# An LSTM over windows inside a graph network: who rounds the inputs, how many gate buffers, and a loop written out

## What was changed

- `x_high` of the four steps for windows of one token (`EARLY` = 4) is still made by GpSimd; that of the 14 later steps is made by ScalarE, as a copy one step ahead, before the gates of the running step (or, where the input has just been written by the step before, after that step's tanh of the cell).
- Each slab has two sets of gate buffers, used by turns of the step's number. In the four early steps, ScalarE's tanh of the cell and VectorE's output of a turn come after the gates and cell of the next turn; `x_low` is made two steps ahead.
- TensorE makes the high*high and low*high recurrent products of gates 0 and 1 once `h_high` is there, and then those with `h_low`; VectorE announces `h_high` by itself.
- The loop of two passes is written out on all engines; `x_low` of the second pass's first two steps is made at the end of the first pass.
- Some semaphores are merged elsewhere, to make room for the new ones.

```diff
-        G = [slot(6 * p, 4) for p in range(2)]
+        G = [[slot(6 * p, 4), slot(12 + 4 * p, 4)] for p in range(2)]
...
+        EARLY = sum(1 for k, c, nb, w, t, last in steps if k == 1)
+
+        def split_early(n):
+            return EARLY <= n + 1 < NS and not late_input(n + 1)
+
+        def turn_of(n, p):
+            return (n, p - 1) if p else (n - 1, 1)
...
# TensorE
-            with pe.Fori(0, SLABS // 2) as i:
+            for i in range(SLABS // 2):
...
-                        if n == 0:
-                            pe.wait_ge(s["hs_ready"], nth(i, p, NS, -1, HS))
-                        pe.wait_ge(s["x_low_ready"], nth(i, p, NS, n))
+                        pe.wait_ge(s[f"x_low_ready{p}"], i * NS + (n + 1))
...
+                            def recur(g, high):
+                                wn, o = (k - 1) * 4 + g, bank[4 * p + g][:, cw]
+                                if high:
+                                    mm(o, Whh_high[:, wn, :], h_high[p][:, cw], start=False, stop=False)
+                                    mm(o, Whh_low[:, wn, :], h_high[p][:, cw], start=False, stop=False)
+                                else:
+                                    mm(o, Whh_high[:, wn, :], h_low[p][:, cw], start=False, stop=True).then_inc(s[f"gates_done{p}"], 1)
+
+                            pe.wait_ge(s["h_high_ready"], nth(i, p, NSL, late))
+                            recur(0, True)
+                            recur(1, True)
                             pe.wait_ge(s["h_low_ready"], nth(i, p, NSL, late))
-                            for g in gates[n]:
-                                wn, o = (k - 1) * 4 + g, bank[4 * p + g][:, cw]
-                                mm(o, Whh_high[:, wn, :], h_high[p][:, cw], start=False, stop=False)
-                                mm(o, Whh_high[:, wn, :], h_low[p][:, cw], start=False, stop=False)
-                                mm(o, Whh_low[:, wn, :], h_high[p][:, cw], start=False, stop=True).then_inc(s[f"gates_done{p}"], 1)
+                            recur(0, False)
+                            recur(1, False)
+                            for g in (2, 3):
+                                recur(g, True)
+                                recur(g, False)
...
# ScalarE
-            with act.Fori(0, SLABS // 2) as i:
-                for n, (k, c, nb, w, t, last) in enumerate(steps):
+            def squash_gates(i, p, n):
+                k, c, nb, w, t, last = steps[n]
+                if n >= 2 or i > 0:
+                    act.wait_ge(s["hs_ready"], nth(i, p, NS, n - 2, HS))
+                for g in gates[n]:
+                    act.wait_ge(s[f"gates_done{p}"], i * NG + (number[n, g] + 1))
+                    go(G[p][n % 2][:, g, 0:nb * w], bank[4 * p + g][:, 0:nb * w], ACT.Tanh if g == 2 else ACT.Sigmoid,
+                       bias=lbias[:, (k - 1) * 4 + g:(k - 1) * 4 + g + 1]).then_inc(s[f"acts_ready{p}"], 1)
+
+            def squash_cell(i, p, n):
+                k, c, nb, w, t, last = steps[n]
+                act.wait_ge(s["c_ready"], nth(i, p, NS, n))
+                go(G[p][n % 2][:, 2, 0:nb * w], cell[p][:, 0:nb * w], ACT.Tanh).then_inc(s["tc_ready"], 1)
+
+            def input_high(i, p, n):
+                act.wait_ge(s["hs_ready"], nth(i, p, NS, written_by[n], HS))
+                go(in_windows(x_high[p][n % 2], n), windows(i, p, n), ACT.Copy).then_inc(s[f"x_high_by_act{p}"], 1)
+
+            for i in range(SLABS // 2):
+                for n in range(NS):
                     for p in range(2):
...
+                        if split_early(n):
+                            input_high(i, p, n + 1)
+                        squash_gates(i, p, n)
+                        if n < EARLY and (n, p) != (0, 0):
+                            m, q = turn_of(n, p)
+                            squash_cell(i, q, m)
+                        if n >= EARLY or (n, p) == (EARLY - 1, 1):
+                            squash_cell(i, p, n)
+                            if n + 1 < NS and late_input(n + 1):
+                                input_high(i, p, n + 1)
...
# VectorE
+            def outputs(i, p, n):
...
+                    v.tensor_tensor(h_high[p][:, cw], G[p][n % 2][:, 3, cw], G[p][n % 2][:, 2, cw], ALU.mult).then_inc(s["h_high_ready"], 1)
+                    v.tensor_tensor(hst[p][:, cw], G[p][n % 2][:, 3, cw], G[p][n % 2][:, 2, cw], ALU.mult).then_inc(s["hs_ready"], 1)
...
-            with dve.Fori(0, SLABS // 2) as i:
+            for i in range(SLABS // 2):
                 late = 0
-                for p in range(2):
-                    input_low(i, p, 0)
+                if i == 0:
+                    for p in range(2):
+                        input_low(i, p, 0)
+                        input_low(i, p, 1)
...
-                        if n + 1 < NS and not late_input(n + 1):
+                        if split_early(n):
                             input_low(i, p, n + 1)
...
+                        if n < EARLY and (n, p) != (0, 0):
+                            m, q = turn_of(n, p)
+                            outputs(i, q, m)
+                            if m + 2 < EARLY:
+                                input_low(i, q, m + 2)
+                        if n >= EARLY or (n, p) == (EARLY - 1, 1):
+                            outputs(i, p, n)
+                            if n + 1 < NS and late_input(n + 1):
+                                input_low(i, p, n + 1)
+                        if n + 2 >= NS and i + 1 < SLABS // 2:
+                            input_low(i + 1, p, n + 2 - NS)
...
# GpSimd
-            with pool.Fori(0, SLABS // 2) as i:
-                for n in range(NS):
+            for i in range(SLABS // 2):
+                for n in range(EARLY):
                     for p in range(2):
-                        before = n - 1 if n == 0 or late_input(n) else n - 2
-                        hold(pool, "hs_ready", nth(i, p, NS, before, HS))
-                        g.tensor_copy(in_windows(x_high[p][n % 2], n), windows(i, p, n)).then_inc(s["x_high_ready"], 1)
+                        if n >= 2:
+                            pool.wait_ge(s[f"acts_ready{p}"], i * NG + (number[n - 2, 3] + 1))
+                        elif i > 0:
+                            pool.wait_ge(s[f"acts_ready{p}"], (i - 1) * NG + (number[NS - 2 + n, 3] + 1))
+                        g.tensor_copy(in_windows(x_high[p][n % 2], n), windows(i, p, n)).then_inc(s["x_high_by_pool"], 1)
```

More of the change, by code:

```diff
@@ L250, in program @@
         eoT = [tiles(20 + p) for p in range(2)]
-        names = """adj_loaded weights_loaded rows_loaded pool_step ident_ready ones_ready adj_turned adjT_ready
+        names = """adj_loaded weights_loaded rows_loaded pool_step ident_ready adj_turned adjT_ready
             weights_turned weights_ready rows_turned rows_ready trace_part
-            trace_spread squared scale_ready square_dve square_act vec_ready vec_done row_ready row_turned dots_ready dots_spread
+            trace_spread squared scale_ready square_dve square_act vec_ready vec_done row_ready dots_ready
             lam_ready prep_dve mask_ready hold_sem diag_ready diag_spread
@@ L263, in program @@
             gnn_tok u_ready gnn_agg h1_ready h_done
-            w_high_ready w_low_ready h_low_ready x_high_ready x_low_ready gates_done0 gates_done1 acts_ready0 acts_ready1 parts_ready c_ready tc_ready hs_ready
-            c_high_parts c_low_parts cn_high_ready cn_low_ready ag_low_ready ahat_step ahat_ready c_z c_z_turned
+            w_high_ready w_low_ready h_high_ready h_low_ready x_high_by_pool x_high_by_act0 x_high_by_act1 x_low_ready0 x_low_ready1 gates_done0 gates_done1 acts_ready0 acts_ready1 parts_ready c_ready tc_ready hs_ready
+            c_high_parts c_low_parts cn_high_ready cn_low_ready ag_low_ready ahat_ready c_z c_z_turned
             c_stats c_aggr c_var c_rstd c_normed c_turned c_x2 c_agg c_agF c_lin c_bn_stats
@@ L441, in _ @@
             tr(bank[5][:, 0:ncol], vecs[0:ncol, :], ident[0:ncol, 0:ncol])
-            pe.wait_ge(s["ones_ready"], 1)
             for b, place, first in ((6, slice(0, 512), 0), (7, slice(0, 512), 512), (5, slice(128, 512), 1024)):
@@ L507, in _ @@
                 ins = mm(bank[7][:, k:k + 1], yrow[0:1, k * P:(k + 1) * P], ones[0:1, 0:1], start=True, stop=True)
-            ins.then_inc(s["row_turned"], 1)
+            ins.then_inc(s["vec_done"], 1)
             pe.wait_ge(s["vec_ready"], 2)
@@ L513, in _ @@
             pe.wait_ge(s["dots_ready"], 1)
-            mm(bank[3][:, 0:2], ones[0:1, :], small[0:1, 16:18], start=True, stop=True).then_inc(s["dots_spread"], 1)
+            mm(bank[3][:, 0:2], ones[0:1, :], small[0:1, 16:18], start=True, stop=True).then_inc(s["vec_done"], 1)
             def x_agg(p, t):
@@ L670, in _ @@
                                 pe.wait_ge(s[f"acts_ready{p}"], i * NG + (number[users[-1], g] + 1))
+                            elif i > 0:
+                                pe.wait_ge(s[f"acts_ready{p}"], i * NG)
```

(70 more changed lines are left out.)

## The program it belongs to

```python
def step(carry, x_t):
    h, c = carry
    g = x_t @ Wih.T + h @ Whh.T + bias
    i, f, gg, o = jnp.split(g, 4, axis=-1)
    c = jax.nn.sigmoid(f) * c + jax.nn.sigmoid(i) * jnp.tanh(gg)
    h = jax.nn.sigmoid(o) * jnp.tanh(c)
    return ((h, c), None)
...
for p in range(1, MAX_SKIP + 1):
    nw = Tv // p
    wins = h[:, :nw * p, :].reshape(Bv * nw, p, Hd)
    last = _lstm_last(Wih[p - 1], Whh[p - 1], bih[p - 1], bhh[p - 1], wins)
    idx = jnp.arange(nw) * p + (p - 1)
    h = h.at[:, idx, :].set(last.reshape(Bv, nw, Hd))
```

## Where the time went without the edit

| | before |
|---|---|
| median of 3 runs (lowest to highest) | 1479.88 us (1479.54 to 1479.98) |
| profiled execution | 1480.31 us |
| its span | 1478.6 us |
| TensorE, VectorE, ScalarE, GpSimd busy in the span | 87%, 69%, 54%, 22% |
| the same from 900 to 950 us, inside the LSTM | 45.99, 45.11, 33.64, 11.49 us of 50 |
| first and last start of the LSTM's first input product (L672) | 869.4 and 1150.6 us |

### Its profile

The page is one execution under the profiler, slowest core; times in us unless marked ns, Lnnn a source line. Parts: engine busy times, 40 slices in busy tenths (PEclk is TensorE's granted clock), DMA queues, the critical chain, the costliest instruction groups (busy, mean ns, idle before and its releaser), DMA issues.

```text
span 1478.6 us, 25179 instructions
## 1 busy us (share of the span) xinstructions
PE 1279.8 (87%) x7907; PEld 925.3 (63%) x7907; DVE 1013.5 (69%) x2997; ACT 803.6 (54%) x1554; POOL 329.5 (22%) x417
## 2 busy tenths in 40 slices
PE   7985778999999999999998579988998599769997
PEld 3653566666676766666765247876786477337764
DVE  4552477677767677677665348987899789556775
ACT  1320567776777777776776247657665344532221
POOL 0000022222222222122121112221222244123441
PEclk9996899999999999999999789999999799889999
DMA  8001322222222222221120000000000000000001
GB/s 234 7 1 40 79 74 60 54 55 53 54 59 57 64 64 60 51 51 43 43 58 1 0 6 1 1 1 0 0 0 0 1 0 0 0 0 22 28 28 36
DMA packets 47530, 51.28 MB, mean 35 GB/s; under 512 B 9015, under 2 KB 27502, under 8 KB 47470
## 3 DMA queue, kind: packets, MB, share of 16 engines
q1 hardware_dynamic: 47470, 50.53, 13.0%
HBM read 12.74 MB, written 4.19 MB: 11 GB/s over the span
## 4 chain that ended last, share of the span: by engine, by line
PE 61%; DVE 16%; ACT 10%; issue 6%; POOL 3%; SPq 3%; DMA 1%; DVEq 0%; ACTq 0%; POOLq 0%
PE bank L432 10%; PE bank L649 7%; PE bank L475 5%; PE bank L557 4%; PE bank L522 3%; PE bank L537 3%; PE bank L766 3%; SPq L388 3%; PE bank L755 2%; PE bank L760 2%; PE bank L672 2%; PE bank L626 2%; PE bank L674 2%; PE bank L673 2%; ACT arena L886 2%
## 5 line engine op out<-in xcount | busy, mean ns | idle before, releaser
L432 PEld LDWEIGHTS bank<-ident,arena 128*128 128x128 f32 x1616 | 198.6, 146 | 147.1 <-issue 83.6
L432 PE MATMUL bank<-ident,arena 128*128 128x128 f32 x1616 | 246.7, 284 | 49.2 <-DVE arena L1069 12.3
L1115 DVE CUSTOM_DVE_ANT_0 arena<-bank,maskb 128x512 f32<-128x512 f32 x256 | 171.2, 684 | 104.8 <-PE bank L537 104.6
L833 ACT ACTIVATE arena<-arena,negmax 128x512 f32<-128x512 f32 x256 | 184.0, 719 | 61.1 <-DVE negmax L1115 60.7
L1381 POOL TENSOR_SCALAR vpe<-mv 128x4 f32<-128x4 f32 x112 | 28.1, 251 | 681.2 <-DVE mv L1079 597.3
L537 PE MATMUL bank<-Ks,Qs 128*128 128x512 f32 x256 | 141.4, 554 | 25.9 <-ACT arena L838 13.3
L886 ACT ACTIVATE arena<-bank,lbias 128x512 f32<-128x512 f32 (+1 forms) x252 | 148.0, 635 | 23.1 <-PE bank L683 15.2
L649 PE MATMUL bank<-adjT,arena 128*128 128x512 f32 x256 | 132.4, 618 | 14.3 <-DVE arena L1192 14.3
L672 PE MATMUL bank<-rounded,Qs 128*128 128x512 f32 (+1 forms) x252 | 98.5, 391 | 33.4 <-DVE ag L1199 33.1
L1421 POOL CAST rounded<-H 128x512 fp32r (+1 forms) x72 | 66.0, 923 | 238.4 <-DVE H L1224 127.6
L1383 POOL TENSOR_TENSOR rstd<-vpe,halves 128x4 f32<-128x4 f32 x112 | 116.4, 1040 | 9.4
(11 more groups left out here) (253 smaller groups left out, 2785.7 us busy)
## 6 DMA issues: line engine op xcount, KB each, us to landing
Qs<-q_high SPq DMA_DIRECT2D x128, 64.0 KB, 2.0
Ks<-k_high SPq DMA_DIRECT2D x128, 64.0 KB, 2.0
Qs<-q_low SPq DMA_DIRECT2D x128, 64.0 KB, 2.0
Ks<-k_low SPq DMA_DIRECT2D x128, 64.0 KB, 2.0
arena<-in_x SPq DMA_DIRECT2D x16, 256.0 KB, 2.7
out<-arena SPq DMA_DIRECT2D x16, 256.0 KB, 2.3
arena<-in_adj SPq DMA_DIRECT2D x1, 1024.0 KB, 5.4
W<-in_L_gnn_W SPq DMA_DIRECT2D x2, 128.0 KB, 2.2
```

Of the source, the lines that this page charges most:

```text
L432: ins = tr(dst[:, t * P:(t + 1) * P], src(t), ident[:])
L833: go(prob[n % 4], prob[n % 4], ACT.Exp, bias=negmax[p][:, n:n + 1], scale=-1.0, accum_out=sums[p][:, n:n + 1]).then_inc(s["probs_ready"], 1)
L1115: v.tensor_tensor_reduce(out=prob[n % 4], in0=bank[n % 4][:, :], in1=maskb[:, tasks[n][0], :], scale=1.0, scalar=3.0e38, op0=ALU.add, op1= ...
```

## A guess before measuring

TensorE was taken to pace the LSTM, about 290 us of the span; 5 us (seam), 3.5 us (one-token turns) and 6 us (VectorE freed) sum to 14.5 us, giving 1465 us, 1453 to 1475 eight times in ten.

## Timing with the edit

| | before | after |
|---|---|---|
| median (lowest to highest) | 1479.71 us (1477.28 to 1481.13), 6 runs | 1468.44 us (1464.03 to 1472.10), 6 runs |
| profiled execution, its span | 1480.31, 1478.6 us | 1466.63, 1464.9 us |

A forecast was written before the change was run, and what follows sets the result against it.

The forecast's parts named there:

- The turns: One-token windows, 16 turns: deferring the cell part makes ScalarE the limit, at most 0.22 us a turn, 3.5 us in all.
- The seam: Between the loop's two passes: written out, with second-pass inputs split early, nearly all the standing time goes; 5 us gained.
- VectorE freed of GpSimd's copies: The 56 later turns: VectorE's products shrink some 0.3 us a turn, 17 us; a third counted, 6 us.
- TensorE is mostly the limit there: The 56 later turns: TensorE mostly sets the pace, so only a third of VectorE's 17 us counts, 6 us.
- The strongest way to the other side: ScalarE's 56 copies, 35 us: two thirds ahead of awaited gates cost 23 us, ending near 1494 us; slower 0.09.
- The recurrent products begun early: LSTM recurrent products: no row shows TensorE waiting there, so beginning with the rounded part should bring little by itself.

## Afterwards

### Why the prediction was right, and where it was wrong

The total was forecast well, 1465 us (1453 to 1475) against 1468.44 us, and so was the place. That the sum came so near is partly luck, because its errors ran against each other: of its three terms one was too small, one nearly right but not for the reason given, and one came to nothing, and an order of products that was counted as "little" cost 3.0 us.

**The main cause.** The gain lies in the one-token steps and the seam between the two passes. With TensorE's clock at the start of the stage made equal (the trace of after had 1.5 us from a higher one), the LSTM fell from 290.14 to 277.85 us, and 11.15 of these 12.29 us are there. Two parts of the change made them. The first is postponing the cell: a turn fell from 2.90 to 2.25 us because ScalarE no longer waits for the cell, whose tanh comes after the next turn's gates. With that alone undone, turns take 2.59 us, these stretches are 4.8 us longer, and the program runs at 0.9975 of before (0.9959 to 0.9992), against 0.9923 for the whole (0.9905 to 0.9942). Put alone into the kernel before, it gives turns of 2.25 us, 7.4 us in these stretches, and 0.9955 (0.9932 to 0.9978). The second is making the second pass's remainders ahead: without it the changed kernel loses 6.1 us at the seam, TensorE standing for 4.5 us and then working at half clock (granted 0.50) for 6 us. Left out one at a time, the two come to 4.8 + 6.1 = 10.9 of the 11.15 us.

**The turns: too small.** The prediction took 0.22 us a turn, 3.5 us in all: what ScalarE's listed work, 2.05 us of gates and 0.63 us of tanh, left of a turn of 2.90 us. This is the step that failed. The turn came out at 2.25 us, and postponing was worth 4.8 us (undone in the changed kernel) to 7.4 us (alone in the kernel before). Half of the error is the row that was read: the 2.05 us are from the second turn after the seam, in which ScalarE was following TensorE. Its three gates began 0.67 to 0.69 us apart, each 0.03 to 0.10 us after the end of its last matmul. One turn later in the same trace they take 1.83 us, and the idle time before the tanh is 0.54 us, not 0.22:

```profile
1021.82 1.83 ACT L886 ACTIVATE arena<-bank,lbias 128x512 f32<-128x512 f32 x3
1024.19 0.63 ACT L889 ACTIVATE arena<-arena 128x512 f32<-128x512 f32 x1 [0.54 <-DVE arena L1211]
```

The other half is that durations were added. Consecutive instructions overlap, so that gates of 1.83 us and a tanh of 0.63 us hold ScalarE for 2.25 us, not 2.46. The Trainium skill, in "ScalarE: Activation LUTs", section "What ACT_TABLE_LOAD costs", says that back-to-back activations overlap by about 93 ns. The trace agrees: the gates of this row are listed with 0.67 to 0.69 us and start 0.57 us apart.

**The seam: right in place and nearly in size, but not by the loop.** It was priced at 5 us, for the written-out loop and the early split together. Leaving out the early split alone costs 6.1 us in the changed kernel; where the cell is not postponed, and as many gates stand ahead of the first tanh as before, the seam is 3.5 us shorter than before (2.91 and 6.37). The written-out loop did not shorten it: with the loop written out and the cell postponed, but nothing prepared, the seam took 8.87 us, or some 7.16 us without the second turn's gates. The table load of 1.28 us, gone there, was not on the path: before, ScalarE stood idle for another 1.55 us after it, until TensorE's first gate.

**VectorE freed of GpSimd's copies: no net gain.** The prediction counted a third of 17 us, 6 us. VectorE did lose 24.6 us of work, and the stretched cell product fell from 1101 to 688 ns. But with all copies of the later steps left out, whoever makes them, the LSTM took 263.62 us; with GpSimd making them 277.80 us; with ScalarE making them 276.35 us, or 277.85 us with the slower clock at the start. Either maker costs 14.2 us, of which a part may be TensorE's clock (granted 1.00 in the later steps with nobody rounding, 0.985 with either), and the timed ratios, 0.9931 with GpSimd and 0.9923 with ScalarE, agree. What failed is the step "TensorE is mostly the limit there": it is in most recurrent steps, 48 matmuls in some 11 us, but not in the first step of a window, where ScalarE's five instructions or VectorE's chain set the pace, nor at the one step that reads what the step before has just written.

**The strongest way to the other side** was that two thirds of ScalarE's 35 us of copies would be in the way. They took 44.8 us, and about a third of that, 14.2 us, was on the path. It did not end the other way because GpSimd's copies had cost as much.

**The recurrent products begun early: "little" had the wrong sign.** The prediction rightly read that TensorE never waits at them. With their former order put back the later steps are 3.0 us faster (one execution of each, at the same granted clock), because the first gate is then complete after three matmuls, not five, and ScalarE starts 0.46 us sooner.

**What stays open.** With GpSimd rounding, the later steps take 0.86 us more than before, although the new product order should cost 3.0 us: some 2 us of the later steps were gained by something that no run isolates. It is not the second set of gate buffers or the written-out loop by itself: the kernel with postponing alone has both, and its later steps take 234.76 us, as before. Part may be the clock, of which TensorE was granted 0.971 in the first pass's later steps before, and 0.986 with GpSimd rounding. That the first stretch's clock differs by chance is inferred from two kernels with the same instructions there, not tried by itself.

### What to carry to other kernels

Where two independent chains share an in-order engine, let the engine do the next turn's ready work before the part that waits for another engine; it needs a second buffer, and the next loop pass has to be prepared ahead or the seam takes a good part of the gain back. Price an engine from start to start, in a turn in which it waits for nobody, not by adding durations. Moving work from one helper engine to another is worth what its removal would be worth on the old one less what it costs on the new one; a run that leaves the work out altogether tells how much there is to win at all.

### What the runs showed of the hardware that was not expected

- ScalarE's instructions overlap: listed at 0.67 to 0.69 us, the gates start 0.57 us apart. In a long row without a pause the listed durations grow while the starts keep their distance: in the kernel after the gates go from 0.67 us at 1004.5 us to 0.84 us at 1019.1 us, still 0.57 us apart. So a listed duration there is no measure of the work.
- A VectorE product with two operands in on-chip memory beside a GpSimd copy takes 1.01 to 1.09 us in most one-token turns of the kernel before, in place of 0.69. The Trainium skill, in "SBUF — State Buffer", section "Who interferes with whom", says that a VectorE instruction with two such inputs contends with a GpSimd instruction that reads there; this trace agrees.
- ScalarE's copy of 512 columns takes 0.65 to 0.66 us where it reads every second element, but 1.10 to 1.15 us where it reads every fourth (four-token windows). The first three of each pass, which follow on an unbroken row, are listed at 0.75 to 0.84 us and left out here.
- The same turn repeats to about 0.02 us from one kernel and pass to another (2.25 to 2.26 us), while whole runs of one kernel spread over 8 us or more; a stretch of the trace tells differences that the total hides.
